# A perceiver block on one core: the last three value tiles of the first pair are loaded into an unused plane instead of the value ring

**Profiler page.** The page is one execution under the profiler, slowest core; times in us unless marked ns, Lnnn a source line. Parts: engine busy times, 40 slices in busy tenths (PEclk is TensorE's granted clock), DMA queues, the critical chain, the costliest instruction groups (busy, mean ns, idle before and its releaser), DMA issues.

```text
span 595.9 us, 7540 instructions
## 1 busy us (share of the span) xinstructions
PE 527.0 (88%) x2490; PEld 296.8 (50%) x2490; DVE 394.9 (66%) x742; ACT 233.5 (39%) x343; POOL 89.5 (15%) x89
## 2 busy tenths in 40 slices
PE   7899879999999999999998999879797389999940
PEld 3587325445345354443563445455455367767720
DVE  2874503778688587786977878787665357766625
ACT  0350201722614417326137218125450266666610
POOL 3000100001001000010010010020100425656410
PEclk9999898999999999999998999879995589999995
DMA  8994279799699897997991996186203949999658
GB/s 306 356 402 171 90 249 382 298 372 394 246 375 383 273 384 278 341 393 273 376 377 55 364 395 235 48 330 248 92 35 112 419 175 375 375 408 389 265 198 282
DMA packets 81627, 171.62 MB, mean 288 GB/s; under 512 B 5169, under 2 KB 38449, under 8 KB 78657
## 3 DMA queue, kind: packets, MB, share of 16 engines
q1 hardware_dynamic: 75104, 156.84, 71.7%
q0 software_dynamic: 3680, 12.06, 5.4%
q10 hardware_dynamic: 2816, 2.39, 1.3%
HBM read 161.05 MB, written 10.22 MB: 287 GB/s over the span
## 4 chain that ended last, share of the span: by engine, by line
PE 66%; DVE 14%; DMA 10%; issue 4%; ACT 3%; SPq 1%; DVEq 0%; POOL 0%; POOLq 0%; ACTq 0%
PE ps L1541 14%; PE ps L1632 12%; PE ps L1817 4%; DMA gu_raw<-in_gu_t 3%; PE ps L1694 3%; PE ps L1776 2%; DMA rows<-in_x 2%; DVE plane L970 2%; DMA vals<-in_ctx 2%; PE ps L1787 2%; PE ps L1788 2%; PE ps L1653 2%; PE ps L1749 2%; PE ps L334 2%; PE ps L335 2%
## 5 line engine op out<-in xcount | busy, mean ns | idle before, releaser
L1632 PE MATMUL ps<-vals,probs_t 128*64 128x512 f32 (+1 forms) x416 | 97.7, 609 | 5.4 <-DMA vals<-in_ctx 3.1
L1541 PE MATMUL ps<-keys,q_cur 128*64 128x401 f32 (+1 forms) x512 | 89.7, 502 | 0.0
L1541 PEld LDWEIGHTS ps<-keys,q_cur 128*64 128x64 f32 x512 | 35.0, 136 | 48.5 <-issue 48.5
L1295 DVE TENSOR_TENSOR wgu_lo<-gu_raw,wgu_hi 128x2048 fp32r<-128x2048 f32 x18 | 41.2, 2292 | 25.9 <-ACT wgu_hi L703 25.9
L1632 PEld LDWEIGHTS ps<-vals,probs_t 128*64 128x64 f32 (+1 forms) x416 | 28.3, 139 | 60.4 <-issue 59.5
L569 POOL DMA_INDIRECT ys<-o_sb,row_i x23 | 44.3, 1927 | 88.3 <-ACT o_sb L736 88.0
L539 POOL TENSOR_TENSOR x_in<-x_in,bv_b 128x512 f32<-128x512 f32 x8 | 10.2, 1271 | 268.8 <-DMA x_in<-in_x 268.8
L1817 PE MATMUL ps<-dn_raw,ht 128*128 128x512 f32 x92 | 45.5, 618 | 1.2 <-ACT ht L730 1.2
L1050 DVE SCALAR_TENSOR_TENSOR plane<-plane,ps 128x512 f32<-128x512 f32 x64 | 40.3, 680 | 5.7 <-PE ps L1694 5.5
L703 ACT CAST wgu_hi<-gu_raw 128x2048 fp32r<-128x2048 f32 x18 | 34.2, 1899 | 15.3 <-DMA gu_raw<-in_gu_t 15.3
L970 DVE TENSOR_TENSOR plane<-q,k 128x2048 f32<-128x2048 f32 x16 | 36.6, 2286 | 0.2
(11 more groups left out here) (238 smaller groups left out, 958.5 us busy)
## 6 DMA issues: line engine op xcount, KB each, us to landing
keys<-in_ctx_t SPq DMA_DIRECT2D x24, 1604.0 KB, 13.0
vals<-in_ctx SPq DMA_DIRECT2D x32, 768.0 KB, 12.0
gu_raw<-in_gu_t SPq DMA_DIRECT2D x23, 1024.0 KB
vals<-in_ctx SPq DMA_DIRECT2D x16, 1024.0 KB, 9.7
keys<-in_ctx_t SPq DMA_DIRECT2D x8, 1592.0 KB, 16.4
dn_raw<-in_down_t SPq DMA_DIRECT2D x23, 512.0 KB, 6.8
vals<-in_ctx SPq DMA_DIRECT2D x16, 512.0 KB
vals<-in_ctx SPq DMA_DIRECT2D x16, 130.0 KB
```

The lines of the kernel that those rows point to most:

```text
L1295: dve.tensor_tensor(wgu_lo[i % 2][:], gu_raw[i % 3][:], wgu_hi[i % 2][:].bitcast(F32), ALU.subtract).then_inc(gu_lo_ok, 1)
L1541: ins = pe.matmul(ps[b * SQ:(b + 1) * SQ, c, 0:width(c)], q_cur[:, k, b * SQ:(b + 1) * SQ], keys[:, c, b * KD + k, 0:width(c)], start=(k = ...
L1632: ins = pe.matmul(ps[b * SQ:(b + 1) * SQ, OUT, :], probs_t[0:w, n, b * SQ:(b + 1) * SQ], vals[0:w, n % RING, b, :], start=(n == 0), stop=( ...
```

**Starting point.**

| what | value |
|---|---|
| median of 3 runs | 603.49 us (596.98 to 605.45) |
| the profiled execution | 597.82 us |
| its span in the trace | 595.9 us |
| TensorE busy | 527.0 us, 88% of the span |
| VectorE, ScalarE, GpSimd busy | 394.9, 233.5, 89.5 us |
| mean granted TensorE clock | 0.943 |

**Reference program.**

```python
x = x + xattn(layernorm(x), ctx, ...)     # q = xn Wq' + bq, k = ctx Wk' + bk, v = ctx Wv' + bv
                                          # softmax(q k') v, 64 queries against 1601 keys
x = x + pairwise_attn(layernorm(x), ...)  # 64 x 64 x 64: relu(signed root of q_i + k_j)
x = x + moe(layernorm(x), ...)            # 8 experts, 2 of them per row
```

**Patch.** A tensor `vals_first` of 3 tiles by 2 sequences (12 KB in each partition) is laid over the plane. Group 3 of the first pair is loaded into it, without the wait for `attend` 0, and `attend` reads it there. Every other load and every other pair is as before.

```diff
         got[0] = place("got0", [P, NP, D], at=at_plane)
+        vals_first = place("vals_first", [P, NT - RING, BP, D], at=at_plane)
...
             def load_vals(p, g):
                 lo, hi = GROUPS[g]
                 slot = lo % RING
-                if g == 3:
+                first = isinstance(p, int) and p == 0
+                into = vals_first if first and g == 3 else vals
+                if g == 3 and not first:
                     sp.wait_ge(pv_done, p * 4 + 1)
-                elif not (isinstance(p, int) and p == 0):
+                elif not first:
                     sp.wait_ge(pv_done, p * 4)
...
-                    sp.dma_start(vals[:, slot:slot + full, b, :],
+                    sp.dma_start(into[:, slot:slot + full, b, :],
...
-                        sp.dma_start(vals[0:TAIL, slot + full, b, :],
+                        sp.dma_start(into[0:TAIL, slot + full, b, :],
...
                 pe.wait_ge(vals_in[g], (p + 1) * (64 if GROUPS[g][1] == NT else 32))
+                source = vals_first if g == 3 and isinstance(p, int) and p == 0 else vals
...
-                                        vals[0:w, n % RING, b, :], start=(n == 0), stop=(n == NT - 1))
+                                        source[0:w, n % RING, b, :], start=(n == 0), stop=(n == NT - 1))
```

**Outcome.** Faster: a run takes 0.7% less time than it did.

| | median | runs |
|---|---|---|
| before | 598.93 us (594.73 to 605.45) | 20 |
| after | 595.66 us (591.11 to 600.79) | 20 |

The ratio is 0.993 with a 95% interval of 0.9903 to 0.9958: 4.2 us of 598.93, between 2.5 and 5.8. It is worked out from all the runs and is not the ratio of the two medians, which lie 3.3 us apart (0.9945). The 20 runs of before contain the three that stood ahead of the prediction, whose median of 603.49 lay high. The profiled execution of after took 596.12 us, its span is 594.1.

A forecast was written before the change was run, and what follows sets the result against it. TensorE, busy 88% of the span, was taken as the bound, stopping 2.6 us for group 3's values in the first pair. −2.6 (wait) − 1.8 (clock) = −4.4 us, from 603.49 to 599.1 us; range 592 to 606.5.

The forecast's parts named there:

- rival A: First pair: only the value wait goes, the clock falls all the same; −2.6 us, 600.9 us; chance 0.30.
- The value wait, −2.6: First pair, before the last group of attend: TensorE's whole 2.6 us stop for the value load goes.
- The load side: SP's queue: group 3 issued at 57.5, landing at about 67; second pair's keys all there by about 84; cost nothing.
- O: Transfers of one queue land in order, so the moved load costs key chunk 3 ahead of it nothing; 0 us.
- The clock, −1.8: First pair's product with Wv: without the value wait the clock stays up, 2.79 us instead of 4.61; the weaker term.
- 0.6 us margin of the key chunks: Second pair's last key chunk lands at 102.6, wanted at about 103.2; keys left there would have limited an earlier start.
- B: Rival: transfers share the rate, key chunk 3 comes up to 1.8 us late; −0.8 us, 602.7 us; chance 0.07.
- C: Rival: clock comes back later in the expert tiles, 2.4 us per tile, 606.3 us with three tiles; chance 0.15.
- D: Rival: the change does nothing because group 3 lands late anyway; 603.5 us; chance 0.03.
- The base: The 4.4 us were taken off 603.49 us, the median of the runs shown, giving 599.1 us.

The follow-up runs named there:

- keep_wait: Changed kernel, but the group 3 load into the plane still waits for the first attend; 597.72 us, ratio 0.9988 to the kernel before.
- wait_two: Changed kernel, but the group 3 load is held until the second attend is through; 601.35 us, ratio 1.0036 to the kernel before.
- fill_before: Kernel before, with six idle matmuls in the first pair's two stops after the value wait; 598.21 us, ratio 1.0005 to the kernel before.
- vals_ahead: Changed kernel, with group 3 issued ahead of key chunk 3 and x instead of behind them; 599.06 us, ratio 0.9995 to the kernel before.
- fill_after: Changed kernel, with six idle matmuls in the first pair's two remaining stops; 596.16 us, ratio 0.9976 to the kernel before.
- keys_late: Changed kernel, but the second pair's key loads are held until the first attend is through; 595.91 us, ratio 0.9964 to the kernel before.
- fill_exp_before: Kernel before, with sixteen idle matmuls in the first pair's two stops and its wait for the exponentials; 597.38 us, ratio 0.9954.

**Why the prediction was right, and where its steps were not.**

The forecast was 4.4 us; the medians say 3.3, the ratio 4.2. Much of that agreement is luck: one step, 1.8 of the 4.4, failed, and another 0.5 us, which the prediction did not have, came in its place. What the profiles show, 2.8 us at the second pair and 3.2 to 3.3 at the fourth, lies nearer to rival A's 2.6 than to 4.4.

- **The value wait, −2.6: right.** It is gone in all three profiles of the changed kernel, the second pair begins 2.7 to 2.8 us earlier, and this reaches the eighth pair. keep_wait shows that it is the issue and not the place. wait_two shows the other direction: 2.2 us more of the wait cost 4.3 us at the second pair, 2.0 of them by the clock, and 2.2 us by the ratio. The 2.6 is the size of one execution: in keep_wait and fill_before, where the held load landed sooner, the wait was 1.8 and 1.9 us.
- **The load side: right.** Group 3 was issued at 58.23 where 57.5 was forecast (the first scores began 0.7 later too), key chunk 3 landed after 6.6 us as before, and the keys of the second pair, issued from 60.55 to 69.91, were there with DMA idle from 85, forecast 84. (A KB here is 1024 bytes, so the 6404 KB take 16.7 us at 392 GB/s and not 16.3.) O, on which this rested, was shown by vals_ahead.
- **The clock, −1.8: wrong.** The step that failed is "the remaining thin stretch is shorter than that one and interrupted by transposes, so I take it that the clock stays up". The product with Wv took 4.60, 4.61 and 4.61 us, and the second pair's scores began at 92.31, which is 91.6 when the later start of the first scores is taken off: A's 91.8, not 90.0. fill_after shows that the two stops have a part in it: with them filled the product takes 3.07. They are not the whole cause, since in keep_wait the clock stays up behind the same two stops; what else decides is open. The term was also too large: at a clock of 1.00 the first pair's product takes 2.99 to 3.07 us, not the 2.79 of the second pair, so about 1.5 was to be had. So rival A had the mechanism, for which I had put 0.30 against 0.45.
- **What was missing.** I saw the 0.6 us margin of the key chunks and used it only to ask what happens to the keys after the change. It also says something of the kernel before: its 1.5 us of low clock could hardly have been won, because the keys would have been late by about as much (fill_before 1.3, keep_wait 1.6). The change moves this limit away. What that is worth hangs on the clock of the changed kernel. All three of its profiles have the low clock, so at the third pair they stand 2.2 to 2.4 us ahead of keep_wait, about as far as the 2.7 to 2.8 ahead of before: what the change takes off the key stops, the low clock takes back. Only with the stops filled in both, fill_before against fill_after, does the freed limit count in full: 4.0 us at the third pair (−0.35 and −4.34), of which 1.9 are the wait and 1.3 the key stops. The 0.5 us in the third pair's stage come on top in three profiles; no run tried its cause.
- **B, C and D.** B and D fell. C's mechanism, falls of the clock elsewhere, is real in size (1.5 us given back in five profiles, and the last column of the table). No profile shows that the change as such brings more of them: the fall in the seventh pair's stage is in none of the four of before and of the changed kernel, and was seen only where the clock had stayed up in the first pair's product.
- **The base.** 599.1 us was worked out from a median of three runs that lay 4.6 us above the median of 20. As a ratio it was 0.9927.

How the measured 3.3 to 4.2 us divide between the wait, the 0.5 and the keys is not settled: the intervals, 0.9903 to 0.9958 and its repeats, take in 2.6 alone as well as 4.4.

**What to carry to other kernels.**

A load that waits for its slot holds all that is queued behind it; look for bytes that are idle at that time, and when you remove such a wait, work out the next limit both with and without the stall, since two limits a microsecond apart hide each other. A gain that hangs on the clock should be argued from the stops that remain, and where they remain, filling them with idle matmuls can be worth more than the wait: here the sixteen of them took 595.67 us to 590.47, more than the change itself had brought. The six in the two stops alone brought nothing that can be measured (596.16 beside 595.88).

**What the runs showed of the hardware that was not expected.**

Behind two stops of 0.9 and 0.7 us with four transposes between them the granted clock fell from 2.4 to 1.2 GHz for most of the next 4.5 us (0.62 in after) in seven profiles: before, the three of the changed kernel, keys_late, vals_ahead and wait_two. In keep_wait it stayed at 1.00 behind the same two stops. It also stayed up behind the value waits of 2.6, 1.9 and 1.8 us in before, fill_before and keep_wait, while it fell with the 2.6 us for the exponentials and with value waits of 4.8 and 2.2 us in wait_two and fill_exp_before. So a stop's length alone does not tell it. And SP is itself a cost: four issues in front of a wanted load delay it by 1.9 us before a byte of it has moved (vals_ahead).
